# Attention scores in an eight-sequence tower: the maximum pass on the other row half, plain reads of the input for mixing, and setup moved in among the first stages

### Which function is being tuned?

```python
h = einsum('bhid,oi,od->bho', x, weighted_sum, weight)        # mixing, x: 8 x 512 x 4 x 256
h = ln(h + (h@w_q)(h@w_k)^T * 16 @ (h@w_v))                   # attention without softmax
h = ln(h + ffn(h))                                            # r, k, v with a shift by one position
h = ln(h + gated_linear_scan(h))
# softmax attention, 16 heads of 16 values, rotary q and k
attn = softmax(q k^T / sqrt(16)); x1 = ln(h + (attn v) @ Wo + bo)
# 8 experts, the best 2 for each token, 1024 hidden units
out = ln(x1 + sum over the best 2 of weight * (gelu(x1 @ W1 + b1) @ W2 + b2))
```

### Which lines change?

Three parts. The `max` matmul n now takes the heads of the other parity, so that it reads the partitions that the `exp` matmul n in front of it does not read; the results are the same, in another order. The mixing's transposes take runs of 128 neighbouring values of the input and not every fourth one; the combined mixing weights follow that order, and are built by a VectorE product ahead of TensorE transposes and not behind them. The setup's loads are put in three lots with a semaphore each, the first two tiles of the input go out second, the list starts with the setup's stages among the first mixing stages, and the large fills of VectorE (the padded stacks) come later.

```diff
-SETUP_MATS = 3
-MATS = ("ws", "wq", "wk", "fr", "fk", "fv", "ai", "ar")
+SETUP_MATS = 2
+MATS = ("wq", "wk", "fr", "fk", "fv", "ai", "ar")
...
+START = tuple(("wc", u, -13.0) for u in range(4)) + tuple(("wT", m, -12.2 + 0.25 * m) for m in range(len(MATS))) + (
+    ("fill", -11.6), ("at16", -9.6), ("cap0", -9.0), ("cap1", -8.6))
...
+    for stage in START:
+        timed.append((stage[-1], (stage[0], 0) + stage[1:-1]))
...
-        plan = place(SETUP + ORDER)
+        plan = place(ORDER)
...
+        spread = [flat(s[c][:]) for c in range(KC)]
...
-            with nc.allow_non_contiguous_dma(reason="columns and broadcasts of small weights, once"):
-                for dst, src in LOADS:
-                    sp.dma_start(dst, src).then_inc(w_loaded, 16)
...
+            with nc.allow_non_contiguous_dma(reason="columns and broadcasts of small weights, once"):
+                sp.dma_start(wsn, rows(a["L0_tok_weighted_sum"])).then_inc(ws_loaded, 16)
+                sp.dma_start(tokw[:], rows(a["L0_tok_weight"])).then_inc(ws_loaded, 16)
+                for m in range(2):
+                    load_x(m)
+                for dst, src in MAT_LOADS:
+                    sp.dma_start(dst, src).then_inc(mats_loaded, 16)
+                for dst, src in LOADS:
+                    sp.dma_start(dst, src).then_inc(rest_loaded, 16)
...
             pe.wait_ge(pool_setup, 2)
-            pe.wait_ge(w_loaded, 16 * N_LOADS)
-            for m in MATS:
...
-            pe.wait_ge(dve_setup, 3)
...
-                if kind == "max":
+                if kind == "wc":
+                    pe.wait_ge(spread_ready, 1)
+                    g = room(pe, key)
+                    for k in range(2):
+                        for c in range(KC):
+                            k0 = (2 * key[2] + k) * P
+                            ins = tr(g[:, k * D + c * P:k * D + (c + 1) * P], spread[c][:, k0:k0 + P], ident[:])
+                    ins.then_inc(fill_sem(key), 1)
...
+                elif kind == "wT":
+                    if key[2] == 0:
+                        pe.wait_ge(mats_loaded, 16 * len(MATS))
...
+                elif kind == "max":
                     g, n = key[2:]
                     if n == 0:
                         pe.wait_ge(st_loaded[g], 16 * STACK_DMAS * (b + 1))
-                    pair, qt, e = n // 8, n % 8 // 2, n % 2
+                    pair, qt, e = n // 8, n % 8 // 2, 1 - n % 2
                     part = slice(64 * e, 64 * e + 64)
                     mm(room(pe, key), qst[part, g, pair, qt * P:(qt + 1) * P], kst[part, g, pair, :],
                        start=True, stop=True).then_inc(fill_sem(key), 1)
...
-                    xv = xin[:, m % 2].rearrange("p (c q d) -> p d c q", c=2, d=DP)
                     for k in range(DP):
-                        kk = DP * u + k
-                        ins = tr(g[:, k * P:(k + 1) * P], xv[:, kk // 2, kk % 2, :], ident[:])
+                        k0 = (DP * u + k) * P
+                        ins = tr(g[:, k * P:(k + 1) * P], xin[:, m % 2, k0:k0 + P], ident[:])
                     ins.then_inc(fill_sem(key), 1)
...
+                    if m == 0:
+                        for u in range(4):
+                            copied(pe, ("wc", 0, u))
...
+                    if b == 0:
+                        for m in range(SETUP_MATS, len(MATS)):
+                            copied(pe, ("wT", 0, m))
+                        copied(pe, ("at16", 0))
+                        pe.wait_ge(rest_loaded, 16 * len(LOADS))
...
-            for k in range(2 * DP):
-                link(v.tensor_tensor(wc[:, k, :], wT0[:, mat("ws"), k % 2, :], wb[:, :, k // 2], ALU.mult))
...
+            dve.wait_ge(ws_loaded, 32)
+            for c in range(KC):
+                ins = v.tensor_tensor(spread[c].rearrange("p (i d) -> p i d", d=DP), wsn[:, c, :].unsqueeze(2).to_broadcast([P, D, DP]),
+                                      tokw[:, c, :].unsqueeze(1).to_broadcast([P, D, DP]), ALU.mult)
+            ins.then_inc(spread_ready, 1)
...
+                if kind == "wc":
+                    src = full(dve, key).rearrange("p (k n) -> p k n", k=2)
+                    v.tensor_copy(wc[:, 2 * key[2]:2 * key[2] + 2, :], src).then_inc(drain_sem(key), 1)
+                elif kind == "wT":
+                    m = key[2]
+                    src = full(dve, key).rearrange("p (c n) -> p c n", c=KC)
+                    v.tensor_copy(wT0[:, m] if m < SETUP_MATS else wT[:, m - SETUP_MATS], src).then_inc(drain_sem(key), 1)
+                elif kind == "fill":
...
+                elif kind == "fill":
+                    for q in NQ2:
+                        v.memset(vp[q][:], 1.0)
+                    v.memset(ps[:, RINGS["av"][0], :], 0.0)
+                    v.memset(qst[:].bitcast(F32), 0.0)
+                    v.memset(kst[:].bitcast(F32), 1.0)
+                    link(v.memset(ones[:], 1.0))
+                    dve.sem_inc(stacks_filled, 1)
...
-                    head, qt = 2 * (n // 8) + n % 2, n % 8 // 2
+                    head, qt = 2 * (n // 8) + 1 - n % 2, n % 8 // 2
```

More of the change, by code:

```diff
@@ L25 @@
 EPS = 1e-5
-N_LOADS = 28
 WRING = 3
@@ L43 @@
 NO_BANK = ("ln", "nrm", "xr", "xk", "res", "at", "cap", "sq", "gx0", "gx1", "gx2", "sin", "cos", "stack", "h3in",
-           "bo", "sme", "top", "scat")
+           "bo", "sme", "top", "scat", "fill", "cap0", "cap1")
 MIXING = -12.4
+START = tuple(("wc", u, -13.0) for u in range(4)) + tuple(("wT", m, -12.2 + 0.25 * m) for m in range(len(MATS))) + (
+    ("fill", -11.6), ("at16", -9.6), ("cap0", -9.0), ("cap1", -8.6))
 FIRST = (("hT0", 0, -8.00), ("hT0", 1, -7.94), ("g", -7.80), ("gv", -7.62), ("bm", -7.46), ("y", 0, -7.30),
@@ L84, in schedule @@
             timed.append((at + g + 3 + 0.42, ("avT", b, g)))
+    for stage in START:
+        timed.append((stage[-1], (stage[0], 0) + stage[1:-1]))
     timed.sort(key=lambda item: item[0])
     return [key for _, key in timed]
-SETUP = [("wT", m) for m in MATS] + [("at16",)]
 def place(order):
@@ L210, in tower @@
         ncols = sbuf(p1, "ncols", [P, 2, KC])
+        tokw = sbuf(p1, "tokw", [P, KC, DP])
         hcols = sbuf(p1, "hcols", [P, KC])
@@ L255, in flat @@
             return ap.rearrange("p a n -> p (a n)")
-        wnat = probs[:].rearrange("p b c n -> p (b c n)").rearrange("p (m c n) -> p m c n", m=len(MATS), c=KC)
-        wb = flat(s[0][:]).rearrange("p (o d) -> p o d", d=DP)
+        wnat = probs[:].rearrange("p b c n -> p (b c n)").rearrange("p (m c n) -> p m c n", m=len(MATS) + 1, c=KC)
+        wsn = wnat[:, len(MATS)]
+        spread = [flat(s[c][:]) for c in range(KC)]
         wT0 = flat(w12[0][:])[:, 0:SETUP_MATS * KC * D].rearrange("p (m c n) -> p m c n", m=SETUP_MATS, c=KC)
@@ L268, in tower @@
         turned = [[w3[q][:], ka[q]] for q in NQ2]
-        w_loaded = sem("weights_loaded")
-        pool_setup, dve_setup, act_setup = sem("pool_setup"), sem("dve_setup"), sem("act_setup")
-        dve_own, act_own, pool_own = sem("dve_own"), sem("act_own"), sem("pool_own")
+        ws_loaded, mats_loaded, rest_loaded = sem("ws_loaded"), sem("mats_loaded"), sem("rest_loaded")
+        pool_setup, spread_ready = sem("pool_setup"), sem("spread_ready")
+        cap_in, cap_log, caps_ready = sem("cap_in"), sem("cap_log"), sem("caps_ready")
+        dve_own, pool_own = sem("dve_own"), sem("pool_own")
         x_loaded, x_used = sems("x_loaded"), sem("x_used")
@@ L287, in tower @@
         table_ready, blank_ready, padded = sem("steps_ready"), sem("blank_ready"), sem("padded")
-        blanked = sem("blanked")
+        blanked, stacks_filled = sem("blanked"), sem("stacks_filled")
         attention_done, biases_loaded, w2_loaded = sem("attention_done"), sem("biases_loaded"), sem("w2_loaded")
@@ L306, in bcast @@
             return ap.rearrange("(o n) -> o n", o=1).broadcast_to([P, n])
[L308 to L313, removed]
+        MAT_LOADS = [(wnat[:, n], rows(a[name])) for n, name in enumerate((
+            "L0_attn_w_q", "L0_attn_w_k", "L0_ffn_W_r", "L0_ffn_W_k", "L0_ffn_W_v", "L1_attn_Wi", "L1_attn_Wr"))]
+        LOADS = [(wv0[:], rows(a["L0_attn_w_v"])), (wqk[:, :, 0:D], rows(a["L1_ffn_Wq"])),
                   (wqk[:, :, D:2 * D], rows(a["L1_ffn_Wk"])), (wv1[:], rows(a["L1_ffn_Wv"])),
@@ L329, in _ @@
         def _(sp):
-            with nc.allow_non_contiguous_dma(reason="columns and broadcasts of small weights, once"):
-                for dst, src in LOADS:
-                    sp.dma_start(dst, src).then_inc(w_loaded, 16)
             def load_x(m):
                 sp.dma_start(xin[:, m % 2, :], x_src[m]).then_inc(x_loaded[m % 2], 16)
-            for m in range(2):
-                load_x(m)
+            with nc.allow_non_contiguous_dma(reason="columns and broadcasts of small weights, once"):
[7 more added lines that the diff above has]
+                    sp.dma_start(dst, src).then_inc(rest_loaded, 16)
             def load_stack(b, g):
+                if (b, g) == (0, 0):
```

(51 more changed lines are left out.)

### What did one profiled run look like?

The page is one execution under the profiler, slowest core; times in us unless marked ns, Lnnn a source line. Parts: engine busy times, 40 slices in busy tenths (PEclk is TensorE's granted clock), DMA queues, the critical chain, the costliest instruction groups (busy, mean ns, idle before and its releaser), DMA issues. The chain is left out here.

```text
span 2053.8 us, 27834 instructions
## 1 busy us (share of the span) xinstructions
PE 1733.7 (84%) x8664; PEld 1168.1 (57%) x8665; DVE 875.6 (43%) x2072; ACT 832.8 (41%) x1767; POOL 372.0 (18%) x346
## 2 busy tenths in 40 slices
PE   4778888998998999999898899962999999999910
PEld 3656644554554545545444343422999999999900
DVE  4124374555565564665666566622011111111158
ACT  1343436545446445445445444440433333333302
POOL 1011111101300300211311201031122222222233
PEclk9989999987988999899888776785999999999955
DMA  5102321121221221121121222126666666666553
GB/s 160 52 21 84 76 69 50 51 79 47 76 68 57 67 76 58 59 64 48 57 66 40 63 85 65 38 93 240 183 183 186 184 183 183 180 180 180 133 155 101
DMA packets 113869, 207.45 MB, mean 101 GB/s; under 512 B 16976, under 2 KB 65360, under 8 KB 113776
## 3 DMA queue, kind: packets, MB, share of 16 engines
q1 hardware_dynamic: 97312, 177.21, 27.4%
q0 software_dynamic: 16464, 29.08, 7.0%
HBM read 155.11 MB, written 50.59 MB: 100 GB/s over the span
## 5 line engine op out<-in xcount | busy, mean ns | idle before, releaser
L767 DVE TENSOR_REDUCE mx<-ps 128x1 f32<-128x512 f32 x512 | 342.4, 687 | 281.8 <-PE ps L468 272.2
L642 ACT ACTIVATE probs<-ps 128x512 f32<-128x512 f32 x512 | 293.2, 595 | 297.6 <-PE ps L476 285.3
L1117 PEld LDWEIGHTS ps<-xTe,w 128*128 128x128 f32 x2304 | 270.6, 193 | 5.4 <-issue 1.8
L1117 PE MATMUL ps<-xTe,w 128*128 128x128 f32 x2304 | 271.2, 276 | 1.2 <-ACT xTe L1141 1.2
L476 PE MATMUL ps<-qst,kst 64*128 64x512 f32 x512 | 227.3, 559 | 49.8 <-ACT probs L642 48.7
L1127 PE MATMUL ps<-w,heT 128*128 x1152 | 260.5, 379 | 0.0
L468 PE MATMUL ps<-kst,qst 64*128 64x512 f32 x512 | 202.5, 466 | 51.7 <-DVE mx L767 50.5
L1170 DVE TENSOR_TENSOR ye<-ps,b 128x256 f32<-128x256 f32 x72 | 30.6, 424 | 480.8 <-PE ps L1127 474.5
L476 PEld LDWEIGHTS ps<-qst,kst 64*128 64x128 f32 x512 | 84.7, 205 | 259.0 <-issue 180.5
L1127 PEld LDWEIGHTS ps<-w,heT 128*128 128x128 f32 x1152 | 213.3, 190 | 26.2
L1189 POOL DMA_INDIRECT x_all<-ye,xrow x72 | 112.2, 1559 | 435.0 <-DVE ye L1173 419.8
(11 more groups left out here) (213 smaller groups left out, 2032.4 us busy)
## 6 DMA issues: line engine op xcount, KB each, us to landing
w<-in_L_ffn_W_dram SPq DMA_DIRECT2D x72, 1024.0 KB, 5.7
xin<-in_x_dram SPq DMA_DIRECT2D x32, 512.0 KB, 3.6
qst<-qk_parts SPq DMA_DIRECT2D x192, 64.0 KB
kst<-qk_parts SPq DMA_DIRECT2D x192, 64.0 KB
xrow<-xs SPq DMA_DIRECT2D x72, 136.0 KB, 4.3
qk_parts<-qkhi SPq DMA_DIRECT2D x32, 256.0 KB, 2.1
qk_parts<-qklo SPq DMA_DIRECT2D x32, 256.0 KB, 2.1
w<-in_L_ffn_W_dram POOLq DMA_DIRECT2D x8, 1024.0 KB, 13.7
```

Source lines behind the costliest of these rows:

```text
L642: fn(probs[:, n // 4 % 2, n % 4, :], full(act, key), ACT.Exp, scale=HD ** -0.5).then_inc(drain_sem(key), 1)
L767: v.tensor_reduce(mx[:, g % 2, qt, head:head + 1], full(dve, key), AX_X, ALU.max).then_inc(drain_sem(key), 1)
L1117: ins = mm(pH[j][:, f, :], w1[:, r % WRING, kc, f * P:(f + 1) * P], xTe[j][:, kc, :], start=kc == 0, stop=kc == KC - 1)
```

### What were the times without the change?

| | |
|---|---|
| time, median of 3 | 2040.61 us (2030.06 to 2048.2) |
| profiled execution | 2055.54 us, span 2053.8 us |
| PE busy | 1733.7 us (84%) |
| VectorE busy | 875.6 us (43%) |
| ScalarE busy | 832.8 us (41%) |
| mean granted clock of TensorE | 0.875 |
| `exp` matmuls, L476 | 512, 227.3 us busy, 559 ns mean |
| `max` matmuls, L468 | 512, 202.5 us busy, 466 ns mean |
| maxima, L767 (VectorE) | 512, 342.4 us busy, 687 ns mean |
| exponentials, L642 (ScalarE) | 512, 293.2 us busy, 595 ns mean |

### What was predicted before the run?

The prediction took TensorE to bound the kernel in the attention's stretch. From 2041 us it took 136 us for the pairs and 13 us for the setup, and added 45 us coming back: 1937 us, range 1875 to 2000.

### What happened to the run time?

The kernel now needs 3.3% less time.

The changed kernel took 1972.52 us (median of 4 runs, 1972.18 to 1983.98) beside 2044.4 us for the kernel before (median of 4, 2030.06 to 2051.42): a ratio of 0.9671, 95% interval 0.9606 to 0.9736. It is faster by 3.3%.

The account below looks back on a forecast made before the run.

Parts of the forecast that it names:

- the bound: Between 230 and 1369 us, in the attention, TensorE bounds the kernel, busy for nine tenths of the slices.
- the mechanism of a pair: In the attention, an `exp` matmul and the `max` matmul behind it run together once they read opposite halves.
- gain for one pair: Each attention pair gains one start interval: 0.33 us at full clock, 0.56 us at the lower, taken as 0.39 us.
- number of pairs: In the attention, about 480 pairs gain and some 130 `max`-to-`exp` neighbours lose their overlap: net 350 intervals.
- give-back: In the attention, more frequent waits for maxima and a clock lowered by idle time bring 45 us back.
- the clock: In attention stretches with little other work, idle time can lower TensorE's clock; its cost is part of the 45 us.
- the strided reads: In the mixing's transposes, strided reads cost little, eight taking no longer each than four plain ones: no gain.
- The setup: At the start, TensorE begins mixing near 10 us and not at 35.34 us, with the same work: 13 us less.
- The pairs: In the attention, pairs of score matmuls on opposite halves save 350 intervals of 0.39 us: 136 us less.

### Why was the prediction right?

Most of the gain of 3.3% comes from the row half of the `max` matmuls: an `exp` matmul and the `max` matmul behind it now read opposite halves of the rows and run at the same time. With that index alone changed, the kernel took 1983.48 us beside 2059.13 us for the kernel before (ratio 0.965, interval 0.959 to 0.9709); with all but that index changed, 2046.91 us (0.9969, interval 0.9937 to 1.0002). The prediction forecast 1937 us, and 1972.52 us was measured, inside its range of 1875 to 2000. It had the bound and the mechanism of a pair right. Its gain for one pair, its number of pairs and its give-back were all too large, the clock moved the other way, and the strided reads did cost time.

**What bounds the kernel.** The prediction said TensorE, in the stretch of the attention. That held: its busy time fell from 1733.7 to 1648.5 us and the span fell by 83.2 us, while VectorE's and ScalarE's busy times stayed (875.6 to 873.3 and 832.8 to 827.8 us).

**Two score matmuls on opposite halves of the rows run together.** That held. Where `exp` started at 536.55 us, `max` at 536.89 and the next work at 537.22, the changed kernel starts both at 810.49 and the next work at 810.92. The Trainium skill, in "TensorEngine Tiling (Array Packing)", Key Properties, states that different tiles of the array can load weights and multiply in parallel; the trace agrees, with both loads and both matmuls of a pair at 1240.61.

**The size of one gain: over-sized.** The prediction took the distance of two starts, 0.33 us at full clock and 0.56 us at the lower, 0.39 us in the mean. A lone pair, from its first start to the start of the work behind it, went from 0.67 to 0.43 us and from 1.15 to 0.73 us: a gain of 0.24 or 0.42 us, with the same mix of clocks 0.285 us. In the traces the 229 lone pairs hold TensorE for 173 us before and for 116 us with the index alone changed, 0.25 us each. What stays is at the pair's edges. The first load starts together with its own matmul (both 1240.61), and the load of the work behind the pair starts only with that work (1241.33, 1241.34). The page "TensorEngine Tiling (Array Packing)" of the Trainium skill, Key Properties, says that a change of tiling mode drains the engine; the traces before and after agree: wherever 64-row work and 128-row work follow each other, the load of the second starts at most 0.07 us before the recorded end of the first, while within 128-row work a load starts up to 1.06 us before the end of the matmul ahead of it.

**The number of gains: over-counted.** The prediction took 480 pairs, less 130 neighbours that would lose their overlap: 350. Counted in the list of stages, neighbours on opposite halves become 329 more, which is near; but neighbours are the wrong thing to count. 229 runs of score matmuls are a lone pair, 65 have two pairs and 35 three or four. A run of two pairs gains nothing: before, its four matmuls already took only 0.67 us (546.71 to 547.38), the time of a lone pair, because each half works off its own two. If a run lasts as long as the half with more of its matmuls, the change takes 254 matmuls out of that sum over all runs, and 254 × 0.285 is 72 us. In the traces all score runs together hold TensorE for 339 us before and 274 us with the index alone changed: 65 us less, 57 of them in the lone pairs. With only those 342 of 512 maxima changed whose unit of two has a lone pair in it, the kernel took 1987.67 us (0.9685), nearly everything. With only the other 170 changed it took 2038.82 us (0.9922), but at a like clock (0.886) 2039.27 us beside 2041.33 and 2041.93 us, so next to nothing. What the count leaves out are third pairs that a wait for a bank cuts off from their run: the runs of three and four pairs went from 71 to 62 us, most of the other 8.

**What comes back: over-sized, and the clock the other way.** The prediction set 45 us for more waits and a lower clock. TensorE's waits for maxima rose from 50.5 to 57.9 us and for exponentials from 48.7 to 50.1 us, together 9 us, and the mean granted clock did not fall: 0.875 before, 0.889 after in the profiled executions. Two executions at nearly one clock, the changed kernel at 0.880 (1983.98 us) and the one without its row half at 0.878 (2037.83 us), lie 54 us apart. The kernel before at 0.886 (2041.33 and 2041.93 us) and the one with the row half alone at 0.887 (1985.86 us) lie 56 us apart. So, as an estimate, some 55 us are work that TensorE no longer does one after the other, about the 65 us less 10 us of waits, and the other 16 or so of the 72 us measured for the index alone go with a higher clock. That 254 × 0.285 also gives 72 us is a coincidence. The clock was mostly higher with the row half changed: the two kernels without it had 0.870 to 0.886 in 29 executions, 25 of them at or below 0.878; the eight executions with it, alone or in the changed kernel, had 0.880 to 0.895. Whether and how the change brings that clock is open.

**The setup: 13 us forecast, 9.2 us in the trace** (first `max` matmul at 221.3 and not 230.5 us). The mixing does start early, at 9.74 us for 35.34, but TensorE then stops for 11.8 us behind VectorE's fills of the padded stacks, a wait that the prediction did not look for. With the fills put later the first `max` matmul came at 215.8 us.

**The strided reads: the step that missed.** The prediction held that they cost nothing, since eight of them took no longer each than four plain transposes. That set a long group beside a short one. Like beside like, eight took 1.12 us with the stride and 1.04 us without, four held TensorE for 0.68 and 0.59 us, and the weight load fell from 212 to 141 ns, with the reads alone changed. It is some 4 us over the program. Setup and reads together were worth 6 us by the ratio of the times (13 to none) and 7 to 11 us between executions at a like clock.

That the sum came within 35 us is in part luck. The pairs were forecast at 136 us and saved 65; the give-back was forecast at 45 us, and the waits took 9 or 10 while the clock gave some 16 us more. The errors ran against each other.

### What carries over to other kernels?

When small-contraction matmuls sit between full-height ones, try neighbours on opposite row halves, and cost a lone pair from its first start to the start of the work behind it: here only one stream was saved, 0.24 of 0.67 us, and the edges stayed. Count runs by the half with more matmuls, not by neighbours; a run that already had two on each half gained nothing. Before a difference of a per cent is put down to an edit, set executions with the same granted clock beside each other. An early fill in an in-order list can hold up what stands behind it, here TensorE for 11.8 us: put a long fill behind the copies that free the banks, and look what it delays next.

### What did the runs show of the hardware?

- Matmuls on the two row halves didn't hold to the list's order between the halves: with the order lower, lower, upper, upper, both `exp` matmuls, the first and the third, lay in 0.50 us from 546.71, ahead of the `max` matmuls at 547.05, and four took 0.67 us, as long as two on one half.
- In the traces before and after, between 64-row and 128-row work in either order, no load started more than 0.07 us before the recorded end of the last matmul of the other kind.
- A weight load whose source has a stride of four values took 212 ns and not 141 ns, and held TensorE for 0.01 to 0.02 us more each time.
- The time of one and the same kernel went with its mean granted clock: 1972.4 us at 0.889 and 1983.98 us at 0.880 for the changed kernel, 2041.33 us at 0.886 and 2059.13 us at 0.872 for the kernel before.
